# Fused transformer blocks with a QR rotation: pivot operations with one SBUF tensor input, and gates spread over the tokens by broadcast loads

## The chip, the core and the metric

The kernel runs on one core of a Trainium2 chip. Its metric is the device time of one execution in microseconds (us); of several executions the median is given. The engines are named as in the profile: PE is TensorE, DVE is VectorE, ACT is ScalarE, POOL is GpSimd, and SP is the queue that issues the transfers (DMA) between DRAM and the on-chip memories SBUF and PSUM.

## The reference

32 sequences of 32 tokens with 144 features pass through four blocks, all steered by one condition vector per sequence. Three are transformer blocks; the third of the four is a rotation of the features.

```python
def transformer_block(x, c):                    # blocks L0, L1, L3
    ada = silu(c) @ ada_w + ada_b               # six vectors of 144 per sequence
    shift_a, scale_a, gate_a, shift_m, scale_m, gate_m = split(ada, 6)
    x = x + gate_a * attention(modulate(layernorm(x), shift_a, scale_a))
    return x + gate_m * mlp(modulate(layernorm(x), shift_m, scale_m))

def rotation_block(x, c):                       # block L2
    U, _ = qr(P)                                # P is 144 x 64
    R = expm(A(silu(c) @ W.T + b))              # a 64 x 64 skew matrix per sequence
    z = x @ U
    return x + (z @ R - z) @ U.T
```

In L0 the attention is over the 16 heads of one token; in L1 and L3 it is over the 32 tokens of one sequence.

## The kernel before

The 1024 tokens are eight tiles of 128 (`t`), four sequences (`B = 4`) to a tile. `n` counts the transformer blocks 0, 1, 2. Each engine has its own program, written out by hand in order, and the programs meet only in semaphores: an instruction that is not ready holds up everything behind it on its engine.

The rotation's QR and matrix exponential do not depend on `x`, so they are worked off in the gaps of block 0. The QR is a serial chain of 67 steps, placed by hand with `chain(...)` in PE's program and in DVE's: 32 steps on the Gram matrix `W`, a few in between, and 32 steps on `M`. In each step PE copies two rows of the 64 x 64 matrix to all partitions (`bcast_rows`, L283, into PSUM bank 7) and DVE eliminates two columns (`two_rows`). In DVE's order a step is: an inverse of the pivot (L734, for `M` L740, L743 and L745), a copy of the second row to SBUF (`row2`, L708), the pivot's factor (L711), the column of factors `fcol` (L712), the second row brought up to date (L715), the matrix (L719), the second inverse, the second column of factors (L727), and the matrix again (L730). L712 and L727 work on one column of 64 x 1.

The attention of block 0 has its products on POOL: for each tile `qk` (L1330, the products of queries and keys) and `weigh_values` (L1316, probabilities by values), in the order `qk(t)`, `weigh_values(t - 1)`, and from `t = 5` on an addition to `x` (L1291). DVE goes through stages `st`; a stage is counted here from its L955. In order it has:

- `shift_scores(st)`: L955 and L959, after which ACT takes the exponential and POOL can start `weigh_values(st)`
- from stage 3 on `gate1(st - 3)`, L1003
- `weigh_heads(st - 1)`: a sum L988, a chain step, a second L988, a second chain step, and the division L990
- in stage 0 instead one chain step and then the skew matrices (L1044, which waits for the load `ld_v`) and two copies (L1047)
- in stages 1, 2 and 3 the polynomials of the exponential: L809 and L802; L813, L802 and L816; L820, L802 and L823
- `sum_probs(st)` (L976, L977) and two chain steps, and then L955 of the next stage

L990, L1044, L809, L802, L813 and L820 read two tensors in SBUF. L755, once at the end of the steps on `W`, does too. A result of L990 goes to DRAM and back on the SP queue (L245, L251) before PE projects it three stages later.

The gates are wanted once per token, but they come as one row per sequence (`gsb`, 32 x 288 per block). PE spreads them over the partitions by a product with a 0/1 matrix (`spread_gates`, L349), eight per block: those of block 0 in stage 0 of the attention, those of blocks 1 and 2 (16) between the products of block 0's first MLP layer (`fc1`). ACT copies each from PSUM to `gates` (L1233). After the last of them POOL clears `vexp` (L1371), in which `gsb` lay. In `fc1` PE also has chain steps: one after each of the first two units (i = 0, 1) and after each of the last five, and one after each tile of `fc2`.

Of the kernel before, what the change touches and what calls it, by code (L numbers as in the profile page):

```python
# [13 lines left out]
P = 128  # L14
# [46 lines left out]
def fused_blocks(nc, x_in, const_in, ada_w, qkv_w, proj_w, fc1_w, fc2_w, rot_w, seq_mask, out):  # L61
    with ExitStack() as ctx:
# [3 lines left out]
        def sem(name):  # L66
            return ctx.enter_context(nc.semaphore(name))
# [56 lines left out]
        row2 = const[0:R, K_PM:K_PM + 2 * R]  # L124
        UT = sb("UT", [R, D])
# [16 lines left out]
        spread_seq = vexp[:].rearrange("p a b c -> p (a b c)")[0:SEQ, 1024:1024 + T * P]  # L142
# [7 lines left out]
        o_dram = nc.dram_tensor("o_scratch", (SEQ, HEADS, TOK, DH), F32, kind="Internal").ap()  # L150
        v_dram = nc.dram_tensor("v_scratch", (R, SEQ, R), F32, kind="Internal").ap()
# [9 lines left out]
        gseq_ps, gseq_sb, gate_ps, gate_sb = sem("gseq_ps"), sem("gseq_sb"), sem("gate_ps"), sem("gate_sb")  # L161
# [36 lines left out]
        SPREAD_BANK = [2 + i % 3 if i < T else i % 2 for i in range(NB * T)]  # L198
# [13 lines left out]
        def _(sp):  # L212
# [6 lines left out]
            sp.dma_start(spread_seq, seq_mask).then_inc(ld_const, 16)  # L219
# [11 lines left out]

            for r in range(2):
                sp.wait_ge(v_sb, r + 1)
                for q in range(B):
                    i0 = (r * B + q) * 8
                    sp.dma_start(v_dram[i0:i0 + 8].rearrange("i b j -> b i j"),
                                 vsb[32 * q:32 * q + 32, r].rearrange("b (i j) -> b i j", i=8)).then_inc(st_v, 16)
            sp.wait_ge(st_v, 16 * 2 * B)
            for p in range(2):
                sp.dma_start(EG[R * p:R * p + R, 1], v_dram[:, p:SEQ:2, :]).then_inc(ld_v, 16)  # L240

# [25 lines left out]
        def _(pe):  # L267
# [19 lines left out]
            def chain_step(j):  # L287
                if j < PAIR_STEPS:
                    pe.wait_ge(w_ready, j + 1)
                    bcast_rows(W, 2 * j, R + 2 * j + 2)  # L290
                elif j == PAIR_STEPS:
                    pe.wait_ge(lit_in, 1)
                    pe.transpose(ps[0:R, 7, 0:R], W[:, R:2 * R], ident[0:R, 0:R]).then_inc(lit_ps, 1)
                elif j == PAIR_STEPS + 1:
                    pe.wait_ge(lit_sb, 1)
                    pe.wait_ge(ld_const, 32)
                    pe.matmul(ps[0:R, 7, 0:D], LiT[:, :], PT[:, :], start=True, stop=True).then_inc(ut_ps, 1)
                elif j < CHAIN - 1:
# [41 lines left out]
            def spread_gates(i):  # L340

                pe.wait_ge(gseq_sb, i // T + 1)

                if i >= T + 2:
                    pe.wait_ge(gate_sb, i - 1)
                elif 3 <= i < T:
                    pe.wait_ge(gate_sb, i - 2)
                t = i % T
                pe.matmul(ps[:, SPREAD_BANK[i], 0:2 * D], spread_seq[:, t * P:(t + 1) * P],  # L349
                          gsb[:, i // T, :], start=True, stop=True).then_inc(gate_ps, 1)  # L350


# [34 lines left out]
            def expm(e, steps):  # L387

                if e == 0:
                    pe.wait_ge(gate_sb, T)  # L390
# [27 lines left out]
            def ln_transpose(i, h):  # L418

                pe.wait_ge(xn_ready, 2 * i + h + 1)  # L420
                if i >= 1:
                    pe.wait_ge(mod_done, 2 * i + h - 1)
                if i == 2:
                    pe.wait_ge(gate_sb, NB * T)
                if i == 1:
                    pe.wait_ge(ex_act, 2 + SQUARINGS + h)
                    pe.wait_ge(sub_done, T)
                for t in range(HT * h, HT * h + HT):
                    for c in range(2):
# [39 lines left out]
            for n in range(NB):  # L469
# [30 lines left out]
                if n == 0:  # L500

                    pe.wait_ge(ld_const, 32)
# [93 lines left out]
                for st in range(0 if n else ATT0):  # L596
# [6 lines left out]
                    if st == 0:  # L603
                        for i in range(T):
                            spread_gates(i)
                            chain(share(CH_GATES, i, T))
# [29 lines left out]
                def fc1(h):  # L636
                    pe.wait_ge(mod_done, 4 * n + 2 + h + 1)
                    for m in range(MC):
# [10 lines left out]
                        if n == 0:  # L649
                            for j in range(2 * T * i // (2 * MC), 2 * T * (i + 1) // (2 * MC)):  # L650
                                spread_gates(T + j)
# [21 lines left out]
        def _(v):  # L673
# [29 lines left out]
            def two_rows(step, X, k, n1, n2, invert):  # L703
# [8 lines left out]
                f = mark(v.scalar_tensor_tensor(out=fcol[:, k:k + 1], in0=X[:, k:k + 1], scalar=RD[:, k:k + 1],  # L712
                                                in1=neg_below[:, k:k + 1], op0=ALU.mult, op1=ALU.mult))
                v.wait_ge(dve, u)
                row = mark(v.scalar_tensor_tensor(out=row2[:, 1:n1], in0=r1[:, 1:n1], scalar=piv[:, 1:2],  # L715
# [7 lines left out]
                invert(row2[:, 1:2], k + 1)  # L723
                if last:
                    v.wait_ge(dve, own[0])
                    return None
                link(v.scalar_tensor_tensor(out=fcol[:, k + 1:k + 2], in0=X[:, k + 1:k + 2], scalar=RD[:, k + 1:k + 2],  # L727
                                            in1=neg_below[:, k + 1:k + 2], op0=ALU.mult, op1=ALU.mult))
                live = X[:, k + 2:k + 2 + n2]
                return v.scalar_tensor_tensor(out=live, in0=row2[:, 2:2 + n2], scalar=fcol[:, k + 1:k + 2], in1=live,  # L730
# [138 lines left out]
            for n in range(NB):  # L869
# [25 lines left out]
                if n == 0:  # L895
                    chain(CH_QKV * HT)

                    v.wait_ge(ld_const, 32)
# [94 lines left out]
                def gate1(t):  # L993
                    v.wait_ge(pr_ps, T * n + t + 1)
                    if n == 0 and t == 0:
                        v.wait_ge(gate_sb, T)
# [4 lines left out]
                    if n == 1 and t == 0:  # L1001
                        v.wait_ge(gate_sb, T * NB)
# [88 lines left out]
        def _(a):  # L1091
# [39 lines left out]
            for n in range(NB):  # L1131
# [99 lines left out]
                def gates_by_token(i):  # L1231
                    a.wait_ge(gate_ps, i + 1)
                    a.copy(gates[:, i // T, i % T].rearrange("p g f -> p (g f)"),  # L1233
                           ps[:, SPREAD_BANK[i], 0:2 * D]).then_inc(gate_sb, 1)

                for st in range(0 if n else ATT0):
# [22 lines left out]
                for i in range(2 * MC):  # L1259
# [7 lines left out]
                    if n == 0:  # L1267
                        for j in range(2 * T * i // (2 * MC), 2 * T * (i + 1) // (2 * MC)):
                            gates_by_token(T + j)
# [3 lines left out]
        def _(g):  # L1273
# [25 lines left out]
            for n in range(NB):  # L1299
# [66 lines left out]
                if n == 0:  # L1366

                    g.wait_ge(st_v, 16 * 2 * B)
                    g.wait_ge(gate_ps, T * NB)
# [73 lines left out]
```

## Time and profile before

| | us |
|---|---|
| three executions | 551.7, 552.11, 552.41 |
| median | 552.11 |
| the profiled execution | 553.72 |
| its span, first to last instruction | 551.2 |
| mean granted clock of PE | 0.81 of full speed |

| engine | busy us | share of the span |
|---|---|---|
| PE | 395.3 | 72% |
| DVE | 358.8 | 65% |
| POOL | 165.9 | 30% |
| ACT | 128.0 | 23% |

The shares are averages over stages with different limits. The chain that ended last gives PE 46% of the span and DVE 41%. An instruction of an engine that was held up after it had been started shows as a long one, not as idle time. The times of rows are counted from the span's start.

### The profile page before, as it was taken

The numbers are of one execution on the slowest core, as the hardware profiler recorded it, in microseconds if no ns is written. First come the engines' busy times: TensorE is split into PE (matmuls) and PEld (weight loads), VectorE is DVE, ScalarE is ACT, GpSimd is POOL, SyncE is SP. The second block draws the span as 40 slices with busy tenths as digits, with TensorE's granted clock in tenths as the row PEclk, the third lists the DMA queues.
The fourth block names the chain that finished last, engine by engine and source line by source line (L and its number), as shares of the span: only waits on it lengthen the run. The fifth ranks groups of instructions, "written<-read, shape, count | busy, mean of one in ns | idle before, by whom it ended". The sixth has DMA issues, their size and how long they took to land.

```text
span 551.2 us, 8497 instructions
## 1 busy us (share of the span) xinstructions
PE 395.3 (72%) x3201; PEld 262.2 (48%) x3201; DVE 358.8 (65%) x1134; ACT 128.0 (23%) x222; POOL 165.9 (30%) x167
## 2 busy tenths in 40 slices
PE   4599976517273685455799889568688967797697
PEld 3355655415252574444344764335433844355337
DVE  6642458999999898974446785787666144566511
ACT  1021123000010111111133001686312111774230
POOL 3101684370826453510100522801200210332202
PEclk9995658667685887776599757769999966899899
DMA  9932200001010001010000020000000000000001
GB/s 220 201 87 70 48 0 2 7 5 12 1 12 1 11 7 12 7 18 7 0 0 1 2 74 9 0 1 3 1 0 1 1 1 0 1 2 3 1 0 43
DMA packets 24792, 11.98 MB, mean 22 GB/s; under 512 B 21632, under 2 KB 23152, under 8 KB 24672
## 3 DMA queue, kind: packets, MB, share of 16 engines
q1 hardware_dynamic: 24752, 11.45, 10.2%
q8 instruction: 25, 0.41, 0.3%
q14 instruction: 15, 0.12, 0.1%
HBM read 9.74 MB, written 1.70 MB: 21 GB/s over the span
## 4 chain that ended last, share of the span: by engine, by line
PE 46%; DVE 41%; issue 5%; ACT 4%; DMA 2%; POOL 2%; SPq 0%; DVEq 0%; POOLq 0%; ACTq 0%
PE ps L271 9%; PE ps L272 8%; DVE fcol L712 8%; PE ps L661 6%; DVE fcol L727 5%; PE ps L283 4%; PE ps L521 4%; PE ps L430 3%; DVE kexp L988 3%; PE ps L349 3%; PE ps L550 2%; DVE xn L852 2%; DVE rowmax L955 2%; PE ps L537 1%; PE ps L360 1%
## 5 line engine op out<-in xcount | busy, mean ns | idle before, releaser
L1291 POOL TENSOR_TENSOR x<-x,delta 128x144 f32<-128x144 f32 x48 | 23.6, 494 | 124.7 <-DVE delta L1012 65.8
L283 PE MATMUL ps<-W,const 64*64 64x66 f32 x128 | 17.8, 275 | 54.3 <-DVE W L730 53.3
L283 PEld LDWEIGHTS ps<-W,const 64*64 64x64 f32 x128 | 12.8, 171 | 66.8 <-DVE W L730 59.9
L271 PE MATMUL ps<-xmT,w 128*128 128x512 f32 (+1 forms) x60 | 35.4, 674 | 8.3 <-DVE xmT L867 8.3
L1316 POOL TENSOR_TENSOR kexp<-probs,qkv 128x2304 f32<-128x2304 f32 x4 | 24.4, 6101 | 47.2 <-ACT probs L1210 47.2
L661 PE MATMUL ps<-w,hT 128*128 128x144 f32 (+1 forms) x240 | 38.5, 325 | 0.0
L1354 POOL COPY vexp<-qkv 32x144 f32<-32x144 f32 x64 | 24.1, 377 | 43.9 <-ACT qkv L1161 40.2
L661 PEld LDWEIGHTS ps<-w,hT 128*128 128x128 f32 (+1 forms) x240 | 35.7, 219 | 1.6 <-issue 1.2
L1210 ACT ACTIVATE probs<-probs 128x512 f32<-128x512 f32 (+1 forms) x24 | 13.5, 561 | 96.8 <-DVE probs L959 86.7
L712 DVE SCALAR_TENSOR_TENSOR fcol<-W,RD,const 64x1 f32<-64x1 f32 x32 | 35.4, 1107 | 0.0
L1316 POOL TENSOR_TENSOR hT<-probs,qkv 128x2304 f32<-128x2304 f32 x4 | 24.4, 6092 | 35.3 <-ACT probs L1210 35.3
L1161 ACT COPY qkv<-ps 128x432 f32<-128x432 f32 x24 | 12.2, 518 | 93.0 <-PE ps L272 93.0
L430 PE MATMUL ps<-const,xn 128*72 128x128 f32 x96 | 18.6, 359 | 21.0 <-DVE xn L852 17.3
L272 PE MATMUL ps<-xmT,w 128*128 128x512 f32 (+1 forms) x60 | 33.3, 639 | 0.0
L1265 ACT ACTIVATE hT<-ps 128x512 f32<-128x512 f32 (+1 forms) x30 | 17.9, 596 | 62.5 <-PE ps L272 62.5
L1330 POOL TENSOR_TENSOR kexp<-qkv 128x2304 f32<-128x2304 f32 x4 | 21.4, 5356 | 36.4 <-PE ps L360 36.4
L283 PE MATMUL ps<-M,const 64*64 64x64 f32 (+31 forms) x128 | 15.4, 243 | 18.9 <-DVE M L730 18.2
L271 PE MATMUL ps<-wq,xmT 128*128 128x432 f32 x48 | 25.5, 616 | 3.9 <-issue 2.9
L283 PEld LDWEIGHTS ps<-M,const 64*64 64x64 f32 x128 | 11.8, 159 | 34.4 <-DVE M L730 26.3
L1222 ACT COPY oT<-ps 72x256 f32<-72x256 f32 x24 | 8.8, 366 | 78.0 <-PE ps L586 77.8
L734 DVE RECIPROCAL RD<-ps 64x1 f32<-64x1 f32 x32 | 5.1, 159 | 33.3 <-PE ps L283 32.7
L521 PE MATMUL ps<-hT,const 128*128 128x256 f32 x72 | 26.4, 534 | 0.0
(174 smaller groups left out, 927.0 us busy)
## 6 DMA issues: line engine op xcount, KB each, us to landing
kexp<-rot_w_dram SPq DMA_DIRECT2D x1, 2560.0 KB, 20.3
w<-fc_w_dram SPq DMA_DIRECT2D x6, 360.0 KB, 21.6
hT<-ada_w_dram SPq DMA_DIRECT2D x3, 540.0 KB, 6.7
wq<-qkv_w_dram SPq DMA_DIRECT2D x3, 270.0 KB, 5.1
x<-x_in_dram SPq DMA_DIRECT2D x1, 576.0 KB, 3.7
o_scratch<-kexp SPq DMA_DIRECT2D x32, 18.0 KB
o<-o_scratch SPq DMA_DIRECT2D x8, 72.0 KB, 2.2
out_dram<-x SPq DMA_DIRECT2D x2, 288.0 KB, 2.1
```

What stands on the lines that cost most here:

```text
L271: pe.matmul(dst, lhs(0, k0), rhs(0, k0), start=True, stop=False)
L272: return pe.matmul(dst, lhs(1, k1), rhs(1, k1), start=False, stop=True)
L283: mm = pe.matmul(ps[0:R, 7, ROW2 * i:ROW2 * i + stop - k], ident[0:R, k + i:k + i + 1].to_broadcast([R, R]), src[:, k:stop], start=True, s ...
L430: mm = pe.transpose(ps[0:C, 2 * h + c, (t % HT) * P:(t % HT + 1) * P], xn[:, t, c * C:(c + 1) * C], ident[:, :])
L521: mm = pe.matmul(ps[:, t % 2, 0:HEADS * HEADS], ident[:, :], prod_slot[t % 2][:, d * HEADS * HEADS:(d + 1) * HEADS * HEADS], start=d == 0, ...
L661: mm = pe.matmul(ps[:, FC2_BANK[t % 2], 0:D], hT[0:rows, m, t * P:(t + 1) * P], w2[0:rows, s, m, :], start=m == 0, stop=m == MC - 1)
L712: f = mark(v.scalar_tensor_tensor(out=fcol[:, k:k + 1], in0=X[:, k:k + 1], scalar=RD[:, k:k + 1], in1=neg_below[:, k:k + 1], op0=ALU.mult, ...
L727: link(v.scalar_tensor_tensor(out=fcol[:, k + 1:k + 2], in0=X[:, k + 1:k + 2], scalar=RD[:, k + 1:k + 2], in1=neg_below[:, k + 1:k + 2], o ...
L1291: g.tensor_tensor(x[:, t, :], x[:, t, :], delta[:, t % 4, :], ALU.add).then_inc(done, 1)
L1316: g.tensor_tensor(prod_pv[t % 2].rearrange("p (h d k) -> p h d k", h=HEADS, d=DH), pr.unsqueeze(2).to_broadcast([P, HEADS, DH, HEADS]), va ...
L1330: g.tensor_tensor(prod_slot[t % 2].rearrange("p (d h k) -> p d h k", d=DH, h=HEADS), q_.unsqueeze(3).to_broadcast([P, DH, HEADS, HEADS]), ...
L1354: link(g.tensor_copy(dst, src))
```

## The change

Two edits.

The pivot step: L712 and L727 become `tensor_scalar` operations, whose two factors are read as scalars per partition, so that only the column is a tensor input. The second row, after L715, is written to a place in PSUM (`below_row`, bank 7) and no longer to `row2` in SBUF; the second inverse and L730 read it there.

The gates: PE's `spread_gates`, ACT's copies and the 0/1 matrix `seq_mask` with its load go. The row of each block goes from `gsb` to DRAM (one store) and comes back into `gates` by four loads of 32 partitions, each of which reads one row again for each token. These are on the SP queue: store and loads of block 0 ahead of the stores of the rotation's generators, the store of block 1 behind these, the rest behind the loads of `EG`. `gate1` waits for the loads at the first tile of each block.

```diff
+        below_row = ps[0:R, 7, 2 * ROW2:3 * ROW2]
-        spread_seq = vexp[:].rearrange("p a b c -> p (a b c)")[0:SEQ, 1024:1024 + T * P]
+        gate_dram = nc.dram_tensor("gate_scratch", (NB, SEQ, 2 * D), F32, kind="Internal").ap()
...
-            sp.dma_start(spread_seq, seq_mask).then_inc(ld_const, 16)
...
+            def store_gates(n):
+                sp.wait_ge(gseq_sb, n + 1)
+                sp.dma_start(gate_dram[n], gsb[:, n, :]).then_inc(st_gate[n], 16)
+
+            def load_gates(n):
+
+                sp.wait_ge(st_gate[n], 16)
+                by_tile = gate_dram[n].rearrange("(t b) f -> b t f", b=B)
+                for b in range(B):
+                    sp.dma_start(gates[TOK * b:TOK * b + TOK, n].rearrange("p t g f -> p t (g f)"),
+                                 by_tile[b].unsqueeze(0).to_broadcast([TOK, T, 2 * D])).then_inc(ld_gate[n], 16)
+
+            store_gates(0)
+            load_gates(0)
             for r in range(2):
                 sp.wait_ge(v_sb, r + 1)
...
+            store_gates(1)
             sp.wait_ge(st_v, 16 * 2 * B)
             for p in range(2):
                 sp.dma_start(EG[R * p:R * p + R, 1], v_dram[:, p:SEQ:2, :]).then_inc(ld_v, 16)
+            load_gates(1)
+            store_gates(2)
+            load_gates(2)
...
-                f = mark(v.scalar_tensor_tensor(out=fcol[:, k:k + 1], in0=X[:, k:k + 1], scalar=RD[:, k:k + 1],
-                                                in1=neg_below[:, k:k + 1], op0=ALU.mult, op1=ALU.mult))
+                f = mark(v.tensor_scalar(fcol[:, k:k + 1], X[:, k:k + 1], RD[:, k:k + 1], neg_below[:, k:k + 1],
+                                         ALU.mult, ALU.mult))
                 v.wait_ge(dve, u)
-                row = mark(v.scalar_tensor_tensor(out=row2[:, 1:n1], in0=r1[:, 1:n1], scalar=piv[:, 1:2],
+                row = mark(v.scalar_tensor_tensor(out=below_row[:, 1:n1], in0=r1[:, 1:n1], scalar=piv[:, 1:2],
                                                   in1=row2[:, 1:n1], op0=ALU.mult, op1=ALU.add))
...
-                invert(row2[:, 1:2], k + 1)
+                invert(below_row[:, 1:2], k + 1)
...
-                link(v.scalar_tensor_tensor(out=fcol[:, k + 1:k + 2], in0=X[:, k + 1:k + 2], scalar=RD[:, k + 1:k + 2],
-                                            in1=neg_below[:, k + 1:k + 2], op0=ALU.mult, op1=ALU.mult))
+                link(v.tensor_scalar(fcol[:, k + 1:k + 2], X[:, k + 1:k + 2], RD[:, k + 1:k + 2],
+                                     neg_below[:, k + 1:k + 2], ALU.mult, ALU.mult))
                 live = X[:, k + 2:k + 2 + n2]
-                return v.scalar_tensor_tensor(out=live, in0=row2[:, 2:2 + n2], scalar=fcol[:, k + 1:k + 2], in1=live,
+                return v.scalar_tensor_tensor(out=live, in0=below_row[:, 2:2 + n2], scalar=fcol[:, k + 1:k + 2], in1=live,
                                               op0=ALU.mult, op1=ALU.add)
...
-                    if n == 0 and t == 0:
-                        v.wait_ge(gate_sb, T)
+                    if t == 0:
+                        v.wait_ge(ld_gate[n], 16 * B)
...
-                        for i in range(T):
-                            spread_gates(i)
...
-                            for j in range(2 * T * i // (2 * MC), 2 * T * (i + 1) // (2 * MC)):
-                                spread_gates(T + j)
...
-                    g.wait_ge(gate_ps, T * NB)
+                    for i in range(NB):
+                        g.wait_ge(st_gate[i], 16)
```

## Rows read from the trace of the kernel before

**Rows 1.** 69 to 257 us: busy PE, PEld, DVE, ACT, POOL; clock; DMA.

```profile
69.00:257.00 188.00, 105.25 (x1201) 84.01 (x1201) 161.83 (x408) 22.34 (x37) 86.59 (x25) 0.72 0.07 7
```

**Rows 2.** DVE by line and shape: count | busy us, mean ns | idle before.

```profile
L712 DVE SCALAR_TENSOR_TENSOR fcol<-W,RD,const 64x1 f32<-64x1 f32 x32 | 35.4, 1107 | 0.0
L727 DVE SCALAR_TENSOR_TENSOR fcol<-W,RD,const 64x1 f32<-64x1 f32 x31 | 25.3, 817 | 1.1
L712 DVE SCALAR_TENSOR_TENSOR fcol<-M,RD,const 64x1 f32<-64x1 f32 x32 | 14.9, 466 | 0.0
...
L711 DVE TENSOR_SCALAR piv<-ps,RD 64x1 f32<-64x1 f32 x64 | 13.1, 205 | 1.1
...
L740 DVE TENSOR_SCALAR SG<-const 64x1 f32<-64x1 f32 x32 | 4.3, 135 | 0.0
```

**Rows 3.** DVE in order of time in stage 1: start us, duration us.

```profile
88.89 0.42 DVE L955 TENSOR_REDUCE rowmax<-ps 128x16 f32<-128x256 f32 x1
...
91.40 5.05 DVE L712 SCALAR_TENSOR_TENSOR fcol<-W,RD,const 64x1 f32<-64x1 f32 x1
...
96.94 4.80 DVE L727 SCALAR_TENSOR_TENSOR fcol<-W,RD,const 64x1 f32<-64x1 f32 x1
...
105.06 0.31 DVE L990 TENSOR_TENSOR kexp<-kexp,rinv 128x144 f32<-128x144 f32 x1
105.29 1.22 DVE L809 SCALAR_TENSOR_TENSOR EF<-EG,EF 128x1024 f32<-128x1024 f32 x1
...
107.68 0.41 DVE L976 TENSOR_REDUCE rowmax<-probs 128x16 f32<-128x256 f32 x1
...
112.15 0.42 DVE L955 TENSOR_REDUCE rowmax<-ps 128x16 f32<-128x256 f32 x1
```

**Rows 4.** POOL in order of time in the same stage.

```profile
90.30 6.13 POOL L1316 TENSOR_TENSOR kexp<-probs,qkv 128x2304 f32<-128x2304 f32 x1 [9.23 <-ACT probs L1210]
96.37 5.36 POOL L1330 TENSOR_TENSOR hT<-qkv 128x2304 f32<-128x2304 f32 x1
```

**Rows 5.** POOL in order of time: two of its memsets.

```profile
2.71 2.02 POOL L1283 MEMSET w<- 64x2304 f32 x1
...
302.41 4.37 POOL L1371 MEMSET vexp<- 128x5120 f32 x1 [34.02 <-PE ps L349]
```

**Rows 6.** DVE in order of time: two operations during these memsets.

```profile
3.73 1.05 DVE L872 COPY W<-const 64x64 f32<-64x64 f32 x1
...
305.23 0.14 DVE L740 TENSOR_SCALAR SG<-const 64x1 f32<-64x1 f32 x1
```

**Rows 7.** DVE in order of time: stage 4 and the next start, L990 of stage 5.

```profile
161.10 0.42 DVE L955 TENSOR_REDUCE rowmax<-ps 128x16 f32<-128x256 f32 x1
...
184.42 0.42 DVE L955 TENSOR_REDUCE rowmax<-ps 128x16 f32<-128x256 f32 x1
...
194.41 4.72 DVE L990 TENSOR_TENSOR kexp<-kexp,rinv 128x144 f32<-128x144 f32 x1
```

**Rows 8.** DVE in order of time: the end of stage 0.

```profile
82.14 1.23 DVE L1044 TENSOR_TENSOR EG<-EG,const 128x1024 f32<-128x1024 f32 x1
...
83.83 0.42 DVE L976 TENSOR_REDUCE rowmax<-probs 128x16 f32<-128x256 f32 x1
```

**Rows 9.** POOL in order of time: L1316 of stage 0.

```profile
69.65 6.10 POOL L1316 TENSOR_TENSOR hT<-probs,qkv 128x2304 f32<-128x2304 f32 x1 [4.75 <-ACT probs L1210]
```

**Rows 10.** PE: L349 as a group.

```profile
L349 PE MATMUL ps<-vexp 32*128 32x288 f32 x48 | 17.3, 488 | 1.8 <-ACT gates L1233 1.8
```

**Rows 11.** PE in order of time in `fc1`: two of these products.

```profile
297.70 1.23 PE L349 MATMUL ps<-vexp 32*128 32x288 f32 x4
```

**Rows 12.** The SP queue in order of time, where it loads `EG`.

```profile
56.55 1.32 SPq L240 DMA_DIRECT2D EG<-v_scratch  x2
```

**Rows 13.** DMA issues by line: count, KB each, median us from issue to landing.

```profile
EG<-v_scratch SPq DMA_DIRECT2D x2, 256.0 KB, 4.5
```

More of the change, by code:

```diff
@@ L58, with fused_blocks @@
 K_ALL = K_GB + 4
-def fused_blocks(nc, x_in, const_in, ada_w, qkv_w, proj_w, fc1_w, fc2_w, rot_w, seq_mask, out):
+def fused_blocks(nc, x_in, const_in, ada_w, qkv_w, proj_w, fc1_w, fc2_w, rot_w, out):
     with ExitStack() as ctx:
@@ L160, in fused_blocks @@
         silu_done, ones_set, ada_ps, ada_sb = sem("silu_done"), sem("ones_set"), sem("ada_ps"), sem("ada_sb")
-        gseq_ps, gseq_sb, gate_ps, gate_sb = sem("gseq_ps"), sem("gseq_sb"), sem("gate_ps"), sem("gate_sb")
+        gseq_ps, gseq_sb = sem("gseq_ps"), sem("gseq_sb")
+        st_gate, ld_gate = [sem(f"st_gate{n}") for n in range(NB)], [sem(f"ld_gate{n}") for n in range(NB)]
         v_ps, v_sb = sem("v_ps"), sem("v_sb")
@@ L197, in fused_blocks @@
         QKV_BANK = [[4 + t % 3 if t < QKV_FIRST[n] else 7 for t in range(T)] for n in range(NB)]
-        SPREAD_BANK = [2 + i % 3 if i < T else i % 2 for i in range(NB * T)]
         O_BANK = (2, 3, 3)
@@ L295, in chain_step @@
                     pe.wait_ge(lit_sb, 1)
-                    pe.wait_ge(ld_const, 32)
+                    pe.wait_ge(ld_const, 16)
                     pe.matmul(ps[0:R, 7, 0:D], LiT[:, :], PT[:, :], start=True, stop=True).then_inc(ut_ps, 1)
@@ L338, in gates_by_sequence @@
                 mm.then_inc(gseq_ps, 1)
[L340 to L350, printed above, removed]
             def rotation_generators():
@@ L389, in expm @@
                 if e == 0:
-                    pe.wait_ge(gate_sb, T)
                     pe.wait_ge(gseq_sb, NB)
@@ L422, in ln_transpose @@
                     pe.wait_ge(mod_done, 2 * i + h - 1)
-                if i == 2:
-                    pe.wait_ge(gate_sb, NB * T)
                 if i == 1:
@@ L500, in _ @@
                 if n == 0:
-                    pe.wait_ge(ld_const, 32)
+                    pe.wait_ge(ld_const, 16)
                     pe.wait_ge(qkv_sb, T)
@@ L648, in fc1 @@
                             chain(1)
-                        if n == 0:
-                            for j in range(2 * T * i // (2 * MC), 2 * T * (i + 1) // (2 * MC)):
-                                spread_gates(T + j)
                 def fc2(t):
@@ L896, in _ @@
                     chain(CH_QKV * HT)
-                    v.wait_ge(ld_const, 32)
+                    v.wait_ge(ld_const, 16)
                     v.tensor_scalar(kscale[:], kmask[:], gb[:, 2:3], None, ALU.mult)
@@ L1000, in gate1 @@
                         v.wait_ge(x_end, T * n)
-                    if n == 1 and t == 0:
-                        v.wait_ge(gate_sb, T * NB)
                     v.tensor_tensor(delta[:, t % 4, :], ps[:, O_BANK[n], 0:D], gates[:, n, t, 0, :],
@@ L1229, in _ @@
                         deviation(1)
[L1231 to L1234, printed above, removed]
                 for st in range(0 if n else ATT0):
@@ L1240, in _ @@
                         exponential(st)
-                    if st == 0:
-                        for i in range(T):
-                            gates_by_token(i)
-                    elif st < EXPM:
+                    if 0 < st < EXPM:
                         for e in EXPM_AT[st]:
@@ L1266, in _ @@
                                  ACT.Gelu if n < 2 else ACT.Gelu_apprx_tanh).then_inc(gelu_done, 1)
-                    if n == 0:
-                        for j in range(2 * T * i // (2 * MC), 2 * T * (i + 1) // (2 * MC)):
-                            gates_by_token(T + j)
         @block.gpsimd
@@ L1430 @@
         "ada_w": packed["ada"], "qkv_w": packed["qkv"], "proj_w": packed["proj"], "fc1_w": packed["fc1"],
-        "fc2_w": fc2, "rot_w": rot, "seq_mask": np.repeat(np.eye(SEQ, dtype=f), TOK, axis=1),
+        "fc2_w": fc2, "rot_w": rot,
     }
```

## The prediction, made before the kernel with the change was run

> **What bounds the kernel now.** I read the page's busy shares first, then the chain of waits, then DVE's groups by line, and last the order of time of DVE and POOL in block 0. The shares (PE 72%, DVE 65%) name no bound, so the stage has to. From 69 to 257 us, the attention of block 0 with the QR beside it, DVE is busy 161.83 of 188 us and PE 105.25, at a granted clock of 0.72 [rows 1]. But much of DVE's time is no work. L712 works on 64 x 1 and takes 1107 ns on average, while L711, of the same size, takes 205 [rows 2]. Stage 1 shows why: L712 starts at 91.40 and ends at 96.45, L727 starts at 96.94 and ends at 101.74 [rows 3], and POOL's two products end at 96.43 and 101.73 [rows 4]. Each was held until a product of POOL was over. At L711's 0.205 us the excess is 35.4 - 32 x 0.205 = 28.8 us for L712 on `W`, 25.3 - 31 x 0.205 = 18.9 for L727 on `W` and 14.9 - 32 x 0.205 = 8.3 for L712 on `M` [rows 2], 56.0 us in all. The reader is to see that this is a sum of holds, and that a hold can move to the next operation that needs the same thing.
>
> **Does the new operation escape?** Held are operations with two tensors in SBUF. One SBUF input alone is not enough to be free: the copy L872, SBUF to SBUF, 64 elements a partition, takes 1.05 us [rows 6] and ends at 4.78, as a memset of POOL ends at 4.73 [rows 5]. But L740, a `tensor_scalar` from SBUF to SBUF on one element a partition, runs at 305.23 in 0.14 us [rows 6], its mean being 0.135 [rows 2], in the middle of POOL's memset of 302.41 to 306.78 [rows 5]. So one column goes free where 64 are held. The new L712 and L727 have L740's shape and kind; they differ in that their factors are read from SBUF, as L711's is. I take them as free. L730 now reads one operand in PSUM, and is free too.
>
> The Trainium skill (Vector Engine (DVE) Microarchitecture Reference, section Performance modes) speaks against this: a `tensor_scalar` takes both ports when source and destination are in SBUF and their outermost dimension above one is even, or odd and equal on both sides, and a column of one element is equal on both sides; by that rule the pivots would stay held, and the sum would be that of the first rival. L872 agrees with the rule, L740 doesn't.
>
> **Where the holds go.** Free pivots run into L990 and what follows it. Counted from a stage's L955:
>
> - L1316 of POOL starts at 90.30 - 88.89 = 1.41 and ends at 7.54, and L1330 follows for 5.36, to 12.9 [rows 3, 4].
> - L990 comes at 105.06 - 88.89 = 16.17 now. Without the two holds, 5.05 + 4.80 - 2 x 0.205 = 9.44, it comes at 6.7 [rows 3]. It reads two SBUF tensors, so L1316 holds it to 7.5.
> - Stages 1 to 3: L809 (or L813, L820) has two SBUF inputs as well. POOL's L1330 has been waiting when L990 lets go, so L809 is held to 12.9. Now it starts at 105.29 - 88.89 = 16.4. Gain 3.5 a stage, 10.5 for the three. Whether POOL or L809 goes first matters little: if L809 goes first, POOL comes in before L802.
> - Stage 4 has no polynomial. L990 ends at 7.7, and from L976 to the next L955 it is 112.15 - 107.68 = 4.5 [rows 3], so the stage takes 12.2 in place of 184.42 - 161.10 = 23.3 [rows 7]: gain 11.1. POOL needs 6.13 + 5.36 = 11.5 a stage [rows 4], which just fits. PE is behind that at the slow clock: I take 1 us back, 10.1 (bounds 9 and 11.1).
> - Stage 5 ends the steps on `W`: L755 there is held by L1316, and L990, which comes behind it, by L1330. Now L990 leaves at 199.1, 14.7 after the stage's start [rows 7]; then it is some 14.2. Gain 0.5.
> - Stages 6 and 7 step on `M`. POOL has only L1316 left, and a step on `M` has four more small operations than one on `W` (0.15 to 0.2 each, by L740 and L711), so L990 comes at 6.7 + 8 x 0.17 = 8.1, after 7.5. Both holds of L712 are gained whole: 8.3 [rows 2].
> - Stage 0: PE no longer spreads gates there, so the chain step comes at once and L1044 follows; it has two SBUF inputs and waits for POOL's L1316 of 69.65 to 75.75 [rows 9]. It takes 1.25; then L1330 has the port for 5.36 and the two copies L1047, SBUF to SBUF of 64 elements as L872, wait for it: 75.6 + 1.25 + 5.36 = 82.2, L976 at 82.6 in place of 83.83 [rows 8]. From there it is 4.5 as in stage 1 and not 88.89 - 83.83 = 5.1. Gain 1.8. If the copies are not held it is 5.4 more.
>
> Sum in the attention: 1.8 + 10.5 + 10.1 + 0.5 + 8.3 = 31.2 of the 56.0 us of holds.
>
> **The price of the step.** L711 has one factor in SBUF and costs 205 ns against L740's 135 with none [rows 2]: 0.07 for a factor, and part of it for its source in PSUM. A second factor in both new operations is thus 0 to 0.14 a step; the reads and the write of `below_row` in PSUM, for which no row of DVE stands, I bound by the same 0.07. Of 64 steps about half lie on the path, the rest behind holds or PE: 0 to 6 us; I take 2.5.
>
> **The gates.** The 48 matmuls of L349 are 17.3 us [rows 10]; two products take 1.23, so 0.6 each [rows 11]. The eight in stage 0 are counted above. The 16 in `fc1` are on PE's path: 9.8 at most. In the last five units of `fc1` a chain step follows each, and without the gates PE waits there for DVE's step on `M`, so I count half of these eight: 4.9 + 1.1 = 6, bounds 2.5 (if the chain paces all) and 9.8. ACT's copies are off the path. POOL's memset L1371 [rows 5] no longer waits for the last product and goes earlier; it delayed additions that the path hardly needs, 0 to 1, taken as 0. On SP the store and four loads of block 0 come ahead of `v_scratch`'s stores, and `EG` is issued at 56.55 [rows 12] and lands some 5 us later [rows 12, 13], at about 62. L1044 can't use it before 75.6: 13 us of cover, which the new loads must use up before they cost anything. The other two blocks' loads come behind `EG` and ahead of the first store of L990's results, over 20 us later.
>
> **Sum.** 31.2 + 6 - 2.5 = 34.7 us. The profiled execution took 553.7, which gives 519.0; the median of the runs is 1.6 lower (552.11), so I forecast 517. Its own range: more, if PE's clock costs nothing, the copies go free and all gates count (1 + 5.4 + 3.8 + 2.5 = 12.7: 504); less, if the price is 6, `fc1` gives 2.5 and PE takes 2 more in stages 4 to 7 (3.5 + 3.5 + 2 = 9: 526).
>
> **Rivals.**
>
> 1. The new operations are still held, since they go from SBUF to SBUF as L872 does. Then the 56 us stay, and only `fc1` gives 6, less 1 for the price: 547. L872 speaks for it, L740 against. Chance 0.10.
> 2. DVE keeps the port from one operation to the next, POOL's L1330 being served last. Then the copies of stage 0 and the polynomials of stages 1 to 3 go without a hold of 5.36: 21 more, 496. No row shows the two waiting together for long; L727 at 96.94 [rows 3] was held by a product begun at 96.37 [rows 4], which speaks for POOL coming in at once. 0.08.
> 3. The gate loads take up the 13 us of cover and 10 more, so that `EG` and L1044 are late: stage 0 then loses 5 and more: 522 or a little above. 0.04.
> 4. Slower: the second row is in PSUM, and the second inverse waits for DVE's own write to it in each of 63 steps. No row shows such a write. It decides at 37 us over some 45 steps that then lie on the path, 0.8 us a step; at 1 us it gives 560. The nearest row is the 0.07 above, far below. 0.02.
>
> The forecast has 0.75, and 0.01 is left. The range must leave out no more than 2 in 10: from 501 to 531 it holds the forecast with its bounds and rival 3. A run can tell a change of 0.2% from none here. Faster by over 0.2% are the forecast and rivals 1 to 3: 0.96; within 0.2%, a rival 1 or 4 with a larger price: 0.02; slower 0.02.
>
> **What the changed profile would show.** L712 and L727 as `tensor_scalar` at some 0.2 to 0.27 us with no long one among them; L990 in stages 1 to 4 held for about 0.7 us by L1316, L809, L813 and L820 for some 5 us by L1330, the first copy of L1047 for 5 us; stage 4 at 12 to 13 us; no L349 and `fc1` of block 0 some 6 us shorter; `gate1` never waiting for a load; blocks 1 and 2 as long as before. Wrong would make it long rows of the new L712, polynomials that aren't held, or a stage 4 that waits for PE's products or for the way of L990's results through DRAM.

## The result, and the profile after

The kernel with the change takes 520.74 us (median of 517.51, 519.76, 521.72 and 521.78) against 551.9 (550.5 to 552.41): a ratio of 0.943 with an interval of 0.938 to 0.948. 517 was forecast, 501 to 531 its range. The profiled execution took 519.76 us, of which 517.9 are the span; all lines below are of it. The lines of `two_rows` moved up by two: L712 is now L710, L727 is L725, L715 is L713, L730 is L728, L738 the first inverse of a step on `M`. L955 is now L953, L990 is L988, L809, L813 and L820 are L807, L811 and L818, L1044 and L1047 are L1040 and L1043. On POOL L1316 is L1301 and L1330 is L1315.

DVE's groups by line and shape (count | busy us, mean ns | idle before), to be read against [rows 2]:

```profile
L709 DVE TENSOR_SCALAR piv<-ps,RD 64x1 f32<-64x1 f32 x64 | 13.1, 205 | 1.1
L710 DVE TENSOR_SCALAR fcol<-M,RD,const 64x1 f32<-64x1 f32 x32 | 8.2, 257 | 0.0
...
L725 DVE TENSOR_SCALAR fcol<-W,RD,const 64x1 f32<-64x1 f32 x31 | 8.2, 264 | 1.1
L710 DVE TENSOR_SCALAR fcol<-W,RD,const 64x1 f32<-64x1 f32 x32 | 8.2, 256 | 0.0
```

No column operation is held any more: 1107, 817 and 466 ns have become 256, 264 and 257. Where POOL's products now catch DVE is seen in stage 1, in order of time (start, duration), first DVE and then POOL, as in [rows 3, 4]:

```profile
88.53 0.42 DVE L953 TENSOR_REDUCE rowmax<-ps 128x16 f32<-128x256 f32 x1
...
95.49 0.81 DVE L988 TENSOR_TENSOR kexp<-kexp,rinv 128x144 f32<-128x144 f32 x1
96.23 6.38 DVE L807 SCALAR_TENSOR_TENSOR EF<-EG,EF 128x1024 f32<-128x1024 f32 x1
...
108.74 0.42 DVE L953 TENSOR_REDUCE rowmax<-ps 128x16 f32<-128x256 f32 x1
```

```profile
89.94 6.20 POOL L1301 TENSOR_TENSOR kexp<-probs,qkv 128x2304 f32<-128x2304 f32 x1 [6.66 <-ACT probs L1206]
96.10 5.43 POOL L1315 TENSOR_TENSOR hT<-qkv 128x2304 f32<-128x2304 f32 x1
```

L988 ends 0.16 us after L1301, and L807 1.08 us after L1315, nearly its free length. Its counterpart L809 took 1.22 us before [rows 3]: the hold has moved there, and the stage gains what lies between the two holds of before and the one of now. In stage 0, which [rows 8] show for before, L1040 and the two copies are held in the same way, and stage 4, without a polynomial, has only L988 left to hold, for 0.25 us (0.56 in place of 0.31), and is to be read against [rows 7]:

```profile
71.96 6.13 DVE L1040 TENSOR_TENSOR EG<-EG,const 128x1024 f32<-128x1024 f32 x1
78.12 5.42 DVE L1043 COPY const<-const 64x64 f32<-64x64 f32 x2
...
151.57 0.42 DVE L953 TENSOR_REDUCE rowmax<-ps 128x16 f32<-128x256 f32 x1
...
163.92 0.42 DVE L953 TENSOR_REDUCE rowmax<-ps 128x16 f32<-128x256 f32 x1
```

Cut at the same instructions (first L955 or L953, first product of `fc1`, of `fc2`, first transpose of block 1), the two spans compare in four windows each. The columns are the busy time of PE, PEld, DVE, ACT and POOL, PE's granted clock, and DMA. Before:

```profile
68.24:265.75 197.51, 108.93 (x1216) 86.65 (x1216) 167.04 (x417) 23.99 (x39) 87.07 (x26) 0.71 0.07 7
265.75:302.23 36.48, 36.48 (x109) 15.94 (x109) 17.52 (x100) 11.93 (x25) 1.27 (x2) 0.87 0.00 0
302.23:326.44 24.21, 21.91 (x114) 19.54 (x113) 19.47 (x118) 0.42 (x2) 10.32 (x14) 0.65 0.00 1
326.44:551.20 224.76, 173.72 (x1490) 105.44 (x1490) 122.00 (x352) 82.36 (x141) 49.41 (x111) 0.89 0.03 9
```

After:

```profile
69.48:234.90 165.42, 98.15 (x1205) 81.81 (x1205) 144.81 (x417) 21.24 (x31) 88.72 (x26) 0.78 0.11 15
234.90:263.96 29.06, 24.82 (x76) 10.06 (x77) 17.25 (x92) 5.96 (x10) 6.98 (x7) 0.92 0.00 1
263.96:290.04 26.08, 24.68 (x115) 22.02 (x113) 20.77 (x124) 0.00 (x0) 4.65 (x9) 0.55 0.00 1
290.04:517.90 227.86, 176.32 (x1490) 106.70 (x1490) 122.62 (x352) 82.32 (x141) 49.35 (x111) 0.87 0.03 8
```

The attention is 32.1 us shorter, `fc1` 7.4. Then 1.9 go back in `fc2` and 3.1 in blocks 1 and 2, with the same matmuls at a lower granted clock (0.55 for 0.65 and 0.87 for 0.89); and the first stage starts 1.2 later. That is 33.3, the difference of the spans. The later start can't be put to the change: the first stage started at 68.10 to 69.53 us in the kernels below, and two that don't differ up to there had 68.10 and 69.48.

Stage by stage, in us from one L955 (or its counterpart) to the next, with the runs below beside it (each a profiled execution; the last stage is up to `fc1`):

| | 0 | 1 | 2 | 3 | 4 | 5 | 6 | 7 | fc1 | fc2 | blocks 1, 2 |
|---|---|---|---|---|---|---|---|---|---|---|---|
| before | 20.65 | 23.26 | 24.48 | 24.47 | 23.32 | 18.80 | 19.94 | 42.59 | 36.48 | 24.21 | 224.8 |
| after | 19.05 | 20.21 | 21.41 | 21.42 | 12.35 | 18.18 | 15.23 | 37.57 | 29.06 | 26.08 | 227.9 |
| pivots alone | 19.09 | 20.35 | 21.41 | 21.40 | 13.22 | 18.21 | 14.90 | 37.58 | 36.51 | 24.01 | 228.2 |
| gates alone | 19.08 | 23.26 | 24.45 | 24.46 | 22.63 | 18.81 | 19.58 | 42.28 | 28.87 | 25.29 | 227.9 |
| row in SBUF | 19.32 | 20.32 | 21.49 | 21.57 | 18.33 | 18.38 | 19.07 | 41.72 | 28.45 | 26.14 | 224.0 |
| two columns | 19.37 | 23.71 | 24.87 | 24.88 | 23.16 | 18.94 | 19.95 | 42.21 | 31.47 | 25.92 | 228.0 |
| three columns | 19.34 | 23.70 | 24.87 | 24.87 | 23.48 | 18.20 | 20.41 | 42.08 | 31.60 | 26.37 | 228.1 |
| products back | 19.05 | 20.19 | 21.40 | 21.41 | 12.37 | 18.19 | 15.22 | 37.29 | 39.05 | 24.21 | 224.0 |
| products wait | 14.14 | 15.04 | 15.98 | 16.24 | 12.34 | 18.11 | 15.08 | 37.94 | 29.06 | 26.05 | 225.1 |
| middle wait alone | 19.05 | 15.61 | 15.95 | 16.24 | 12.35 | 18.20 | 14.91 | 37.86 | 29.05 | 26.06 | 227.9 |
| stage 5 | 14.15 | 15.02 | 15.97 | 16.23 | 12.34 | 15.50 | 14.92 | 37.62 | 29.03 | 26.18 | 224.9 |
| values wait | 8.98 | 15.38 | 16.06 | 16.68 | 17.70 | 15.59 | 14.90 | 37.58 | 29.29 | 25.28 | 223.6 |

### The profile page after: what moved, and what is told of

It is laid out like the page before. It is cut to its first block, busy times and chain, and to the rows that moved or that the text cites. A ratio compares the mean times of both kernels' runs of the same rounds, so it can differ in the third digit from the quotient of the medians.

```text
span 517.9 us, 8372 instructions
## 1 busy us (share of the span) xinstructions
PE 377.2 (73%) x3153; PEld 254.4 (49%) x3153; DVE 339.2 (65%) x1134; ACT 118.8 (23%) x198; POOL 167.5 (32%) x167
## 2 busy tenths in 40 slices
DMA packets 28152, 15.50 MB, mean 30 GB/s; under 512 B 21856, under 2 KB 26544, under 8 KB 28032
## 4 chain that ended last, share of the span: by engine, by line
DVE 44%; PE 40%; issue 7%; ACT 4%; DMA 2%; POOL 2%; SPq 0%; DVEq 0%; POOLq 0%; ACTq 0%
PE ps L289 9%; PE ps L290 7%; PE ps L659 6%; PE ps L301 4%; PE ps L432 3%; DVE kexp L986 3%; DVE fcol L725 3%; PE ps L552 2%; DVE xn L850 2%; PE ps L523 2%; DVE ps L713 2%; DVE fcol L710 2%; DVE rowmax L953 2%; DVE piv L709 2%; DVE RD L743 2%
## 5 line engine op out<-in xcount | busy, mean ns | idle before, releaser
L659 PE MATMUL ps<-w,hT 128*128 128x144 f32 (+1 forms) x240 | 41.1, 339 | 0.0
L659 PEld LDWEIGHTS ps<-w,hT 128*128 128x128 f32 (+1 forms) x240 | 38.0, 231 | 1.3 <-issue 0.8
L1315 POOL TENSOR_TENSOR kexp<-qkv 128x2304 f32<-128x2304 f32 x4 | 22.5, 5632 | 36.8 <-PE ps L365 36.8
L1301 POOL TENSOR_TENSOR hT<-probs,qkv 128x2304 f32<-128x2304 f32 x4 | 24.6, 6140 | 29.5 <-ACT probs L1206 29.5
L1301 POOL TENSOR_TENSOR kexp<-probs,qkv 128x2304 f32<-128x2304 f32 x4 | 24.6, 6138 | 25.5 <-ACT probs L1206 25.5
L432 PEld LDWEIGHTS ps<-const,xn 128*72 128x72 f32 x96 | 13.9, 156 | 29.6 <-DVE xn L850 18.9
L732 DVE RECIPROCAL RD<-ps 64x1 f32<-64x1 f32 x64 | 9.8, 154 | 26.0 <-PE ps L301 25.5
L863 DVE TENSOR_TENSOR xmT<-ps,mod 72x1024 f32<-72x1024 f32 x12 | 14.6, 1218 | 18.1 <-PE ps L432 18.0
L1008 DVE TENSOR_TENSOR delta<-ps,gates 128x144 f32<-128x144 f32 x24 | 7.3, 306 | 27.4 <-PE ps L659 27.3
L953 DVE TENSOR_REDUCE rowmax<-ps 128x16 f32<-128x512 f32 (+1 forms) x24 | 14.4, 600 | 15.8 <-PE ps L552 15.6
```

What stands on the lines that cost most here:

```text
L659: mm = pe.matmul(ps[:, FC2_BANK[t % 2], 0:D], hT[0:rows, m, t * P:(t + 1) * P], w2[0:rows, s, m, :], start=m == 0, stop=m == MC - 1)
L953: v.tensor_reduce(rowmax[:, t % 2, :], s, AX.X, ALU.max).then_inc(max_done, 1)
L1301: g.tensor_tensor(prod_pv[t % 2].rearrange("p (h d k) -> p h d k", h=HEADS, d=DH), pr.unsqueeze(2).to_broadcast([P, HEADS, DH, HEADS]), va ...
L1315: g.tensor_tensor(prod_slot[t % 2].rearrange("p (d h k) -> p d h k", d=DH, h=HEADS), q_.unsqueeze(3).to_broadcast([P, DH, HEADS, HEADS]), ...
```

## The experiments

Theory: DVE is held by a product of POOL wherever an operation needs what the product holds; a column of one element with one SBUF input does not, and what the change gains is the holds that found no other place. Rivals: the gates made the room; the write to PSUM did it; any SBUF-to-SBUF operation is held.

**The two halves alone.** The kernel before with the pivot edit of the change and the gates as they were, and the other way round.

> The kernel before with the pivot step's edit alone; gates as before. If the prediction's sum holds, the pivot step is worth 31 us of holds less 2.5 us of price, seen as 26 us between the pieces of the two traces: 526 us (522 to 530), with the stretch of fc1 of block 0 still 36.5 us long. If instead the gates made the room (fewer instructions on TensorE and ScalarE in stage 0 and in fc1, DVE no longer waiting), it would be 535 us or more.

> The kernel before with the gates' edit alone; the pivot step as before, and so with its 56 us of holds. By the prediction's sum fc1 of block 0 is 6 us shorter (7.4 by the trace after) and nothing else moves: 546 us (543 to 548). Rival: the gate products in fc1 cost nothing of their own, and fc1 got shorter since the rotation's steps were further along: 551 us, no change.

Measured 523.33 us, 0.951 of before (0.946 to 0.957), and 546.29 us, 0.992 (0.989 to 0.995). The product of the two is 0.943, the ratio of the whole change: within their intervals the halves add up. The table says where each acts: the pivots in stages 1 to 7, the gates in `fc1` (7.6 us less), with 0.3 to 0.7 in stages 4, 6 and 7, and, the other way, in `fc2` (1.1 more). In stage 0 either half alone gives the same 1.6 us, so together they give it once.

**Two columns in place of one.**

```diff
-f = mark(v.tensor_scalar(fcol[:, k:k + 1], X[:, k:k + 1], RD[:, k:k + 1], neg_below[:, k:k + 1],
+f = mark(v.tensor_scalar(fcol[:, k:k + 2], X[:, k:k + 2], RD[:, k:k + 1], neg_below[:, k:k + 1],
...
-link(v.tensor_scalar(fcol[:, k + 1:k + 2], X[:, k + 1:k + 2], RD[:, k + 1:k + 2],
+link(v.tensor_scalar(fcol[:, k + 1:k + 3], X[:, k + 1:k + 3], RD[:, k + 1:k + 2],
```

> The kernel after, but each of the two column operations covers 64x2 and no longer 64x1; the extra column is overwritten before it is read, so the output stays. If it is the number of SBUF tensors that decides, nothing changes: 521 us, and L710 and L725 stay at 0.26 us. If an operation with one SBUF tensor in and one out is held as soon as it has two elements a partition, which is the first rival of the prediction, L710 and L725 are held as L712 and L727 were before, and it is 545 us (540 to 550).

Measured 553.48 us, 1.0065 of before (1.0026 to 1.0105), more than the 540 to 550 of the second theory. One more element a partition takes back the gain of the pivots: the attention is 197.1 us long, and was 197.5 before. `fc1` keeps 5.0 us of its gain, and `fc2` and blocks 1 and 2 take 1.7 and 3.2 more than before. DVE's groups by line and shape in this run:

```profile
L725 DVE TENSOR_SCALAR fcol<-W,RD,const 64x2 f32<-64x2 f32 x31 | 32.6, 1051 | 1.1
L710 DVE TENSOR_SCALAR fcol<-W,RD,const 64x2 f32<-64x2 f32 x32 | 32.2, 1007 | 0.0
L710 DVE TENSOR_SCALAR fcol<-M,RD,const 64x2 f32<-64x2 f32 x32 | 19.2, 600 | 0.0
```

These are the holds of [rows 2] again, on operations with one SBUF tensor. 13 of the operations took more than 2 us (0.27 to 0.28 when free), and each ended within 0.03 us of an operation of POOL: 12 with a product, and the last with a memset. DVE in order of time, then that memset:

```profile
91.04 5.09 DVE L710 TENSOR_SCALAR fcol<-W,RD,const 64x2 f32<-64x2 f32 x1
...
271.35 2.41 DVE L710 TENSOR_SCALAR fcol<-M,RD,const 64x2 f32<-64x2 f32 x1
```

```profile
269.38 4.37 POOL L1357 MEMSET vexp<- 128x5120 f32 x1 [0.48 <-POOL rstd L1282]
```

The number of SBUF tensors is not the whole of it.

**Three columns**, the same edit with a width of three (one, where three don't fit).

> The kernel after, but the column operations cover 64x3; the extra columns are overwritten before they are read, so the output stays. With 64x2 they were held and it was 553 us. If any count above one is held, it is 553 us again (546 to 558); if only an even count is, it is 521 us, with L710 and L725 at 0.27 us.

Measured 553.79 us, 1.0064 of before (1.004 to 1.0088):

```profile
L726 DVE TENSOR_SCALAR fcol<-W,RD,const 64x3 f32<-64x3 f32 x31 | 32.6, 1050 | 1.1
```

An odd count is held as an even one is. The Trainium skill (Vector Engine (DVE) Microarchitecture Reference, section Performance modes) puts an even count, or an odd one that is the same in source and destination, into the mode that takes both ports. The runs with two and three columns agree. A single column has no dimension above one, so by that rule it does not enter the mode; the prediction counted it as odd and equal, and misread the rule there. Read so, L740 [rows 6] and the new L710 (256 ns) agree with it too.

**The second row in SBUF.** The kernel after, with `row2` in place of `below_row`, so that L728 (L727 in that file) again has two SBUF inputs.

```diff
-row = mark(v.scalar_tensor_tensor(out=below_row[:, 1:n1], in0=r1[:, 1:n1], scalar=piv[:, 1:2],
+row = mark(v.scalar_tensor_tensor(out=row2[:, 1:n1], in0=r1[:, 1:n1], scalar=piv[:, 1:2],
```

> The kernel after, but the second row goes back to SBUF, so that L728 alone of a pivot step reads two tensors in SBUF (once in a step of some 4.5 us, where GpSimd's products last 5.4 to 6.2 us). If two SBUF tensors are what is held, L728 takes the holds over that L712 and L727 had, less the way to it: 540 us (535 to 546), with L728 at 4 us or more several times in the stages. If the write to PSUM was needless, or had a price of its own, it is 521 us or a little less.

Measured 530.49 us, 0.964 of before (0.957 to 0.970). By line, and in order of time in stage 4:

```profile
L727 DVE SCALAR_TENSOR_TENSOR W<-const,fcol,W 64x64 f32<-64x64 f32 x31 | 37.8, 1219 | 1.1
L810 DVE SCALAR_TENSOR_TENSOR EF<-EG,EF 128x1024 f32<-128x1024 f32 x1 | 1.2, 1219 | 0.0
...
L806 DVE SCALAR_TENSOR_TENSOR EF<-EG,EF 128x1024 f32<-128x1024 f32 x1 | 1.2, 1218 | 0.0
```

```profile
155.56 3.81 DVE L727 SCALAR_TENSOR_TENSOR W<-const,fcol,W 64x64 f32<-64x64 f32 x1
...
162.18 2.99 DVE L727 SCALAR_TENSOR_TENSOR W<-const,fcol,W 64x64 f32<-64x64 f32 x1
```

The mechanism came as expected (L727 is held for 37.8 - 31 x 0.276 = 29 us), the size did not: 10 us and not 19. By the trace the attention is 14.8 us longer than after; the time grew by less, as blocks 1 and 2 were 3.9 us shorter in this execution, for which no cause is shown (below). In stages 1 to 3 the hold only changes its place, from the polynomial (1.22 us here, 6.4 after) to L727, and the stages are 0.1 to 0.2 us longer than after. It costs where after had next to no hold: in stage 4, where 3.5 + 2.7 us of hold make the stage 6.0 longer, and in stages 6 and 7, 3.8 and 4.2. A pivot step with nothing in its way takes 1.65 us here and 1.66 with the row in PSUM: the write to PSUM itself costs nothing that could be seen, and is needed.

**The gate products put back**, without the copies and waits that belonged to them; nothing reads them.

```diff
+if n == 0:
+    for j in range(2 * T * i // (2 * MC), 2 * T * (i + 1) // (2 * MC)):
+        pe.matmul(ps[:, j % 2, 0:2 * D], ident[0:SEQ, 0:P], w1[0:SEQ, 0, 0, 0:2 * D],
+                  start=True, stop=True)
```

> The kernel after with 16 matmuls of the removed gate products' shape put back into fc1 of block 0 (32 rows by 128x288); nothing waits for them or reads them, and ScalarE's copies stay away. If the products themselves were what fc1 lost, fc1 is 5 to 7.5 us longer again (34 to 36.5 us) and fc2 of block 0 some 2 us shorter, since TensorE comes to it at a higher granted clock: 525 us (522 to 527). If the copies and the waits for them were, fc1 stays at 29 to 31 us and the time at 521 us.

Measured 522.05 us, 0.947 of before (0.942 to 0.952). `fc1` and `fc2` of this run:

```profile
234.55:273.60 39.05, 39.05 (x108) 17.00 (x108) 18.15 (x99) 5.96 (x10) 6.99 (x7) 0.81 0.00 1
273.60:297.81 24.21, 21.97 (x114) 19.54 (x113) 19.83 (x118) 0.00 (x0) 4.66 (x9) 0.64 0.00 1
```

It was the products: without any copy on ACT, `fc1` is 10.0 us longer than after, where 5 to 7.5 were expected, and PE is busy through all of it. An estimated 2.6 of the 10.0 are the clock's: PE, busy throughout before as well, was granted 0.81 here and 0.87 there, and took 39.05 us in place of 36.48 for as many matmuls.

`fc2` is back at 24.21 us, with the clock at 0.64 (0.65 before). That looks as if the products alone had kept the clock up, but the other runs say less. In every kernel of the table the clock falls to its lower level (0.50, which is 1.2 GHz) within `fc2`; the ten matmuls of a tile take 1.49 us ahead of the fall and 2.77 behind it. PE's first two tiles after:

```profile
263.96 1.49 PE L659 MATMUL ps<-w,hT 128*128 128x144 f32 x10
...
266.82 2.77 PE L659 MATMUL ps<-w,hT 128*128 128x144 f32 x10
```

With the products in `fc1`, where PE was busy without a gap, the fall came after the third tile (before, pivots alone, products back). Without them PE waited for DVE in `fc1` (after, it is idle for 4.2 of the 29.06 us), and the fall came after the first tile (after, three columns, products wait, middle wait alone, stage 5), the second (gates alone, row in SBUF, two columns) or the third (values wait, the last kernel below). That last kernel's `fc2`:

```profile
241.10:266.38 25.28, 22.04 (x114) 19.53 (x113) 20.75 (x124) 0.00 (x0) 4.64 (x9) 0.65 0.00 1
```

Its granted clock is that of before, and it is still 1.1 us longer: PE is idle for 3.2 us in place of 2.3, most of it in waits for the chain's steps on DVE. So of the 1.9 us that `fc2` lost by the change, some 1.1 need no change of clock, and an estimated 0.8 go with the earlier fall. What sets the moment of the fall stays open.

The time of the whole moved by 1.3 us only, within what the two intervals allow; blocks 1 and 2 were 3.9 us shorter in this execution, which I can't put down to the edit (below).

**The holds that were left.** In the kernel after, POOL's product of queries and keys (L1315) starts ahead of DVE's polynomial, but is wanted only in the next stage. Waits ahead of it let DVE go first:

```diff
 if t >= 2:
     g.wait_ge(s_ps, t - 1)
+if t == 2:
+    g.wait_ge(eye_set, 1)
+if 3 <= t <= 5:
+    g.wait_ge(ex_dve, t - 2)
+if t == 7:
+    g.wait_ge(heads_out, 5)
```

(`eye_set` is counted up by DVE after L1043.) A second kernel has the middle one alone.

> The kernel after, with waits on GpSimd ahead of its query-key products (L1315), so that none starts while DVE still has an operation of its stage to do that reads two tensors in SBUF: the third product waits for the copies of L1043, the fourth to sixth for the exponential's operations of the stage (L807, L811, L818), the eighth for L988 of stage 5. If the holds that are left after the change are what the stages still lose, stage 0 falls by 4.9 us, stages 1 to 3 by 5 us each and stage 5 by 4.4: some 24 us in all, to 497 us (492 to 503). If GpSimd's products are by now what the stages wait for, or the holds only move to other operations (L974, L975), it is 515 to 525 us.

> The same with the three waits of stages 1 to 3 alone: 15 us of the 24, to 506 us (501 to 511), with L807, L811 and L818 at 1.2 us where they took 6.4. By the rival 515 to 525 us.

Measured 498.1 us, 0.905 of before (0.900 to 0.910), and 501.3 us, 0.909 (0.903 to 0.914). Stages 0 to 3 fell by 4.9, 5.2, 5.4 and 5.2 us in the first, as expected; the middle wait alone gave 15.2 us in stages 1 to 3. The two kernels can be told apart by their stages only, stage 0 above all. Stage 5, where 4.4 us were expected, did not move (18.18 and 18.11), though L988 there went from 4.73 us to 0.29. The reason is in DVE's and POOL's order of time in the first of the two:

```profile
155.99 2.39 DVE L764 COPY M<-UT 64x64 f32<-64x64 f32 x1
```

```profile
152.95 5.37 POOL L1323 TENSOR_TENSOR hT<-qkv 128x2304 f32<-128x2304 f32 x1 [1.25 <-DVE kexp L989]
```

The product starts 9.7 us after the stage's start, 1.3 later than it did; it now ends at 158.32 and the copy of `M` is held until then; the operation ahead of the copy also waited 2.19 us for PE.

**Stage 5, and stage 0.** In the next kernel POOL takes its power ahead of the product of values, and `M` is made from PSUM and not copied from SBUF; in a further kernel the products of values wait too.

```diff
-v.tensor_copy(M[:], UT[:, 0:R]).then_inc(m_ready, 1)
+v.tensor_scalar(M[:], ps[0:R, 7, 0:R], dg[:, 1:2], None, ALU.mult).then_inc(m_ready, 1)
...
+if t == ISD_STEP:
+    pivot_powers()
 if t >= 1:
     weigh_values(t - 1)
```

```diff
 g.wait_ge(exp_done, t + 1)
+if t == 0:
+    g.wait_ge(eye_set, 1)
+elif t <= 3:
+    g.wait_ge(ex_dve, t)
```

> The kernel with the waits ahead of the query-key products (498 us), with two more edits in stage 5, where that one gained nothing: GpSimd takes its power (L1292 of after) ahead of the product of the values, and so starts that product after DVE's product of two SBUF tensors (L753 of after, 4.05 us); and M is made from PSUM and no longer copied from UT in SBUF (L764, 2.39 us in that kernel). If stage 5 is 18.1 us long because these two are held, it falls by 3.8 and 2.2 to 12 us, and the time to 492 us (488 to 495). If TensorE's order (its sums ahead of L316) sets it, stage 5 stays above 16 us and the time at 496 to 498 us.

> The same with GpSimd's products of the values waiting too: the first for the copies of L1043, the next three for the exponential's operations of their stage, so that L1040 in stage 0 is free as well. Theory: stage 0 falls by another 4.9 us, and the later products cost up to 0.7 us in each of the next stages: 489 us (486 to 492). Rival: GpSimd then comes too late for the sums and for the heads, and it is as before this edit or more, 492 to 500 us.

Measured 494.86 us, 0.902 of before (0.897 to 0.907), and 494.21 us, 0.901 (0.895 to 0.908). The first lies in its expected range (488 to 495), but not by the way that was expected: it got 2.6 of 6 us in stage 5. L753's counterpart went from 4.05 to 0.22 us and the making of `M` from 2.39 to 0.28, but L988's is held instead, by the product that was put off. DVE, then POOL:

```profile
149.00 5.47 DVE L989 TENSOR_TENSOR kexp<-kexp,rinv 128x144 f32<-128x144 f32 x1
```

```profile
148.17 6.13 POOL L1303 TENSOR_TENSOR kexp<-probs,qkv 128x2304 f32<-128x2304 f32 x1
```

The second freed L1040 (6.13 to 1.22 us, stage 0 from 14.15 to 8.98) and lost it again in stage 4 (12.34 to 17.70), where the late product holds the division:

```profile
133.80 5.33 DVE L989 TENSOR_TENSOR kexp<-kexp,rinv 128x144 f32<-128x144 f32 x1
```

With it the attention is 1.1 us longer than in the kernel ahead of it. That is the rival's outcome. These two are the fastest kernels here; they can't be told apart, and their intervals overlap that of the kernel of 498.1 us.

## Why the prediction was right, and where it was not

- **Do the new operations escape?** Yes, as taken from L740 [rows 6]: 256 to 264 ns with no long one. The rival in which they stay held would have given 547; the run with two columns shows that it was one element away, and gave 553. The step from L740 to this was bolder than it looked. L740 ran beside a memset, and L712 before, with its two SBUF tensors, went free in the same memset ([rows 5], 302.41 to 306.78), though a product holds it:

```profile
304.79 0.20 DVE L712 SCALAR_TENSOR_TENSOR fcol<-M,RD,const 64x1 f32<-64x1 f32 x1
```

  What spoke for the step is that the copy L872 was held by a memset; that a memset and a product treat a `tensor_scalar` alike was shown only by the runs with one, two and three columns. The rule that the prediction set against the escape was misread there, as said with the three columns.
- **Where the holds go.** As said: L988 ends with L1301, the polynomials of stages 1 to 3 are held for 5.2 us, the copies for 5.0. Rival 2, in which POOL is served last, fell by that. Stages 1 to 3 gained 3.05 to 3.07 each, not 3.5: 9.2 for 10.5. The hold itself was sized rightly: L809 ended 17.62 us after its stage's start and L807 ends at 14.08, 3.54 less. The rest of stage 1 is 0.49 longer: its two steps cost 0.11 more each (next point), which the prediction took off elsewhere, and ahead of the second DVE waits 0.86 us for PE and not 0.60. Stage 4 gained 11.0 (10.1 taken, bounds 9 and 11.1: PE cost nothing there), stage 5 0.6 (0.5), stage 0 1.6 (1.8). Stages 6 and 7 gained 4.7 and 5.0, 9.7 for 8.3.
- **The price of the step.** The last step on `W` of stage 1 before and after starts, in DVE's order of time, with

```profile
110.57 0.16 DVE L734 RECIPROCAL RD<-ps 64x1 f32<-64x1 f32 x1 [0.60 <-PE ps L283]
```

```profile
107.05 0.16 DVE L732 RECIPROCAL RD<-ps 64x1 f32<-64x1 f32 x1 [0.86 <-PE ps L301]
```

  and ends with the next stage's L955 at 112.15 [rows 3] and L953 at 108.74: 1.58 and 1.69 us, 0.11 more. That lies within the 0 to 0.14 and 0.07 a step of the prediction. With half of the 64 steps on the path, as the prediction took, it is 3.5 us for its 2.5; with all of them it would be 7.0, over its bound of 6. How many lie on the path no run separates.
- **The gates.** `fc1` gave 7.4, 7.6 with the gates' half alone; 6 was taken, with 9.8 as the bound. The sum 4.9 + 1.1 does not follow from its own words: half of the second eight products is four, 2.5 us by its 0.6 each, and 4.9 + 2.5 = 7.4. The chain paces its second half as said (PE waits 0.54 us for L728 ahead of its last steps).
- **The step that failed** is "blocks 1 and 2 as long as before", with `fc2` as the tail of block 0 that the sum left out. `fc2` gives back 1.9 us, and that goes with the change: 25.28 to 26.37 us in all kernels without the products in `fc1`, 24.01 to 24.21 in the three with them. The 3.1 us of blocks 1 and 2 can't be put to the change: the stretch with the same 1490 matmuls took 223.6 to 228.2 us from kernel to kernel, at a granted clock of 0.90 down to 0.87, with products in `fc1` (228.2 with the pivots alone, 224.0 with the products put back) and without (224.0 with the row in SBUF). Four executions of the kernel after alone have spans of 515.7 to 520.0 us, at a granted clock of 0.831 down to 0.816. What decides it stays open.
- **The sum.** In the attention 32.1 us were gained for 31.2 - 2.5 = 28.7, in `fc1` 7.4 for 6, so 4.8 more than the sum; 5.0 were given back, and the first stage started 1.2 later, which leaves 33.3 for 34.7. That these nearly cancel is luck.
- **Loads.** `gate1` never waited for the gates; L999's waits are for PE.

## What to carry to other kernels

Where a small DVE operation ends at the same moment as a long GpSimd operation, again and again, count the excess over its free length, and then write down which operation comes next that is held in the same way: the gain is the hold that finds no other place. A wait that makes GpSimd come later, to a place where DVE has only operations that aren't held, was worth some 21 us here (20.6 in the attention; the time went from 0.943 to 0.905 of before), the gates' transfers some 4 and the pivots 27. Only the order of the two engines was changed for it. Every such move has to be followed through its stage and the next ones, since of the last two edits one lost over half of its gain to a division, and the other all of it.

## What the runs showed of the hardware that was not expected

- `tensor_scalar` from SBUF to SBUF was held by GpSimd's products with two and three elements a partition (means of 1051 and 1050 ns on `W`) and not with one (264 ns).
- A memset of GpSimd held a `tensor_scalar` of two elements a partition until its own end (L710 to 273.76 us, the memset to 273.75) and not an operation with two SBUF tensors (L712 before, 0.20 us at 304.79). GpSimd's products held both (L710 of two elements for up to 5.1 us, L712 for up to 5.4).
- Taking work from TensorE can go with an earlier fall of its clock in what follows: with `fc1`'s products gone, the lower level came after the first tile of `fc2` and not the third, the granted clock there was 0.55 in place of 0.65, and nearly the same matmuls took 2.8 us longer. It need not: of the nine kernels without these products, one kept 0.65.
- The Trainium skill (SBUF — State Buffer, section Who interferes with whom) says that whichever of the two engines comes first keeps the ports for its whole instruction. The trace agrees both ways: L807, 0.13 us behind L1315, took 6.38 us, and in stage 0 L1040, which had been waiting when L1315 came at 76.97, went first, so that L1315 took 6.32 us there in place of 5.36.
